# Second attention: GpSimd finishes the rotary of k before it starts that of q

## The chip, the cores and the metric

The kernel runs on one core of a Trainium2 chip. Its time is the device time of one execution in microseconds (us); the runs shown are summed up by their median. TensorE (PE) multiplies matrices, VectorE (DVE) and ScalarE (ACT) do elementwise work and reductions, GpSimd (POOL) does elementwise work beside them, and SyncE (SP) issues the transfers.

## What is computed

A sequence of six blocks on x of 4 x 512 x 256 numbers in float32: mixture of experts, latent attention, mixture of experts, sparse feed-forward, a second attention, sparse feed-forward. The change lies in the second attention. It has 16 heads of width 128 and a batch of 4; each of q and k gets a rotary embedding, and then comes a causal softmax:

```python
x_rot = jnp.concatenate([-x[..., d2:], x[..., :d2]], axis=-1)
return x * cos + x_rot * sin            # rope(x), for q and for k
...
attn = jnp.einsum('bihd,bjhd->bhij', q, k) * scale
attn = jnp.where(causal[None, None], -jnp.inf, attn)
attn = jax.nn.softmax(attn, axis=-1)
o = jnp.einsum('bhij,bjhd->bihd', attn, v).reshape(b, s, N_HEADS * D_K)
return o @ wo.T + bo + residual
```

## The kernel before

Each engine runs its own program in order, and semaphores join them. Function `mha` builds the second attention. Its unit is one head of one batch element: 64 of them, numbered n = 0 to 63 in POOL's order. The heads are pipelined by hand: while step(n) turns the probabilities of head n and multiplies them with the values, the same step computes the scores of head n + 1, applies the rotary to head n + 2 and projects q and k of head n + 3. The order inside a step is written out in `step`, once per engine.

The rotary of one head goes through these hands:

- ScalarE, `take_raw` (L1866), moves projected k and then q from two PSUM banks to the tile `raw` (128 x 2 x 512; index 0 is k, 1 is q).
- SP (L1757) copies `raw` to `swapped` with the two halves of the 128 partitions exchanged: two transfers for k, two for q.
- VectorE, `turn_by` (L1966), multiplies `raw` by `cos` in place, once for k and once for q. It waits for the swap, as it overwrites what the swap reads. Between the two, `step` has other work: the scaling of the probabilities of head n + 1 (`dve_norm`, L1046) and, in the first batch, the splitting of weights (`split`, L1959).
- POOL, `turn` (L1932 to L1939), multiplies `swapped` by `sin` (L1935) and adds it to `raw` (L1939), for k and for q.
- ScalarE, `take_qk` (L1871), rounds k and q to `kT` and `qT`; VectorE, `low_qk` (L1970, L1973), makes their low parts, and both let the next `take_raw` overwrite `raw`.

Behind the cosine of q VectorE takes the last maximum of the scores (L1026), in even heads also the low part of the output (`dve_oT`, L1128, where `u` is even), for which TensorE's output projection waits, then `low_qk`, the other scalings, and the low part of the values (L1977). In the first batch TensorE waits in odd heads for the weights split on L1959 before it projects k. At the end of each batch of 16 heads the next batch's normalised input is turned, and VectorE adds the output to x.

POOL's program for the second attention is `turn` for heads 0 and 1, some statistics of the normalisation, and a loop of `turn` over heads 2 to 63.

Of the kernel before, what the change touches and what calls it, by code (L numbers as in the profile page):

```python
# [1693 lines left out]
def mha(nc, c, name, a, weights, following):  # L1694
# [4 lines left out]
    with ExitStack() as outer:  # L1699
# [43 lines left out]
        with nc.Block() as block:  # L1743
            @block.sync
            def _(sp):
                sp.dma_start(columns[:], w["columns"]).then_inc(s_small, 16)
                for r in range(2):
                    sp.dma_start(bo_rows[r:r + 1, :], w["bo"].rearrange("(o d) -> o d", o=1)).then_inc(s_small, 16)
                sp.dma_start(cos[:], a["rope128"][0]).then_inc(s_small, 16)
                sp.dma_start(sin[:], a["rope128"][1]).then_inc(s_small, 16)  # L1750
                for p in range(PAIRS):
                    weights.load(sp, str(p))
                with sp.Fori(0, B * H) as n:
                    for i in range(2):
                        sp.wait_ge(s_raw, n * 2 + i + 1)
                        for (a0, a1), (b0, b1) in (HALVES, HALVES[::-1]):
                            sp.dma_start(swapped[a0:a1, i, :], raw[b0:b1, i, :]).then_inc(s_swapped[i], 16)  # L1757
# [172 lines left out]
            @block.gpsimd  # L1930
            def _(pool):
                def turn(n):  # L1932
                    for i in range(2):
                        pool.wait_ge(s_swapped[i], n * 32 + 32)
                        pool.tensor_tensor(swapped[:, i, :], swapped[:, i, :], sin[:], ALU.mult).then_inc(s_sin, 1)  # L1935
                    for i in range(2):
                        pool.wait_ge(s_sin, n * 2 + i + 1)
                        pool.wait_ge(s_cos, n * 2 + i + 1)
                        pool.tensor_tensor(raw[:, i, :], raw[:, i, :], swapped[:, i, :], ALU.add).then_inc(s_rot, 1)  # L1939

                ln.pool(pool, 0)
                ln.pool_again(pool, 0)
                pool.wait_ge(ln.ready, 2)
                turn(0)
                turn(1)
                pool.wait_ge(s_rot, 4)
                for b in range(1, B):
                    ln.pool(pool, b)
                for b in range(1, B):
                    ln.pool_again(pool, b)  # L1950
                pool.wait_ge(ln.ready, 2 * B)
                with pool.Fori(2, B * H) as n:
                    turn(n)
# [216 lines left out]
```

## Time and profile before

| what | us |
|---|---|
| median of 3 runs (lowest to highest) | 2399.71 (2399.4 to 2399.96) |
| the profiled execution | 2397.57 |
| its span, first to last instruction | 2395.6 |
| busy: TensorE, VectorE, ScalarE, GpSimd | 2167.9, 1724.0, 1272.2, 722.4 |
| second attention, sine products on POOL (L1935), 128 of them | 166.1 |
| second attention, sums on POOL (L1939), 128 of them | 174.9 |

The second attention lies between some 1389 and 2205 us from the span's start. Times below are microseconds from the start of the span. A row of a timeline has the start, the duration, the engine, the line, the operation, the tiles written and read, their shapes and a count; in square brackets stands the engine's idle time before it and what ended that. A wait of an engine on a port inside an instruction is no idle time in such a view: it is part of the instruction's duration.

### The profile page before, as it was taken

How to read it: one execution, taken by the hardware profiler on the slowest of the kernel's cores; microseconds unless marked ns; L12 is line 12 of the kernel's file. 1: busy time of each engine (PE TensorE's matmuls, PEld its weight loads, DVE VectorE, ACT ScalarE, POOL GpSimd, SP SyncE). 2: the span in 40 equal slices, each digit the busy share in tenths (PEclk: the TensorE clock that was granted, in tenths of full speed). 3: DMA queues.
4: the chain of work that ended last, by engine and by line, in shares of the span. 5: the costliest groups of instructions: out<-in, count | busy, mean ns of one | idle time of the engine just before them, and what ended most of it. 6: DMA issues, size and time to landing. Idle time of an engine off the chain costs nothing. (4 is left out here: it accounts for less than half of the span.)

```text
span 2395.6 us, 38738 instructions
## 1 busy us (share of the span) xinstructions
PE 2167.9 (90%) x13254; PEld 1919.6 (80%) x13254; DVE 1724.0 (72%) x3559; ACT 1272.2 (53%) x2870; POOL 722.4 (30%) x709
## 2 busy tenths in 40 slices
PE   7999978999999997999979768989998998996896
PEld 6888767989898886888858657878887887886686
DVE  6544546878888886544478668888887887886785
ACT  4333245767677774433245336666665666664442
POOL 3100003323223222100034444444443443442344
PEclk9999978989999998999989979999999999999898
DMA  5000120000000002000020021111111221122001
GB/s 181 1 0 0 43 90 12 0 12 0 11 0 0 1 0 99 1 1 0 3 86 1 11 79 45 44 37 45 45 45 37 52 46 36 45 54 66 5 1 36
DMA packets 40391, 76.04 MB, mean 32 GB/s; under 512 B 12482, under 2 KB 19972, under 8 KB 37124
## 3 DMA queue, kind: packets, MB, share of 16 engines
q1 hardware_dynamic: 40260, 74.33, 11.0%
q8 instruction: 77, 1.26, 0.2%
q14 instruction: 54, 0.44, 0.1%
HBM read 34.99 MB, written 2.10 MB: 15 GB/s over the span
## 5 line engine op out<-in xcount | busy, mean ns | idle before, releaser
L1935 POOL TENSOR_TENSOR mha_swapped<-mha_swapped,mha_sin 128x512 f32<-128x512 f32 x128 | 166.1, 1303 | 319.3 <-DMA mha_swapped<-mha_raw 318.8
L512 ACT ACTIVATE moe_silu<-bank 128x512 f32<-128x512 f32 x112 | 67.1, 599 | 322.4 <-PE bank L63 322.4
L593 DVE TENSOR_TENSOR moe_h<-moe_silu,bank 128x512 f32<-128x512 f32 x112 | 77.0, 688 | 199.6 <-ACT moe_silu L512 199.0
L1939 POOL TENSOR_TENSOR mha_raw<-mha_raw,mha_swapped 128x512 f32<-128x512 f32 x128 | 174.9, 1368 | 138.5 <-DVE mha_raw L1966 138.5
L1035 ACT ACTIVATE mha_core_p<-bank,mha_core_neg_max 128x512 f32<-128x512 f32 (+3 forms) x256 | 133.4, 525 | 115.8 <-DVE mha_core_neg_max L1026 115.8
L61 PE MATMUL bank<-moe_xT_hi,moe_w_hi 128*128 128x512 f32 x448 | 181.0, 404 | 0.0
L62 PE MATMUL bank<-moe_xT_lo,moe_w_hi 128*128 128x512 f32 x448 | 179.6, 401 | 0.0
L63 PE MATMUL bank<-moe_xT_hi,moe_lo 128*128 128x512 f32 x448 | 178.5, 398 | 0.0
L1500 POOL TENSOR_TENSOR mla_q_sin<-mla_q,mla_sin 128x128 f32<-128x128 f32 x128 | 56.3, 460 | 353.0 <-ACT mla_q L1428 352.9
L1046 DVE TENSOR_SCALAR mha_core_p<-mha_core_p,mha_core_inv 128x512 f32<-128x512 f32 (+3 forms) x256 | 156.6, 633 | 6.8
L1073 DVE TENSOR_TENSOR mla_core_pT_lo<-bank,mla_core_pT_hi 128x384 fp32r<-128x384 f32 (+1 forms) x192 | 114.9, 599 | 64.2 <-ACT mla_core_pT_hi L1067 63.5
L1035 ACT ACTIVATE mla_core_p<-bank,mla_core_neg_max 128x512 f32<-128x512 f32 (+3 forms) x256 | 134.3, 528 | 48.6 <-DVE mla_core_neg_max L1026 48.5
L1067 ACT ACTIVATE mla_core_pT_hi<-bank 128x384 fp32r<-128x384 f32 (+1 forms) x192 | 101.0, 526 | 95.9 <-PE bank L1059 95.7
L864 POOL TENSOR_TENSOR ffn_h_lo<-ffn_h,ffn_h_hi 128x512 fp32r<-128x512 f32 x64 | 101.3, 1613 | 136.5 <-ACT ffn_h_hi L818 136.5
L61 PE MATMUL bank<-moe_w_hi,moe_h_hi 128*128 128x256 f32 x448 | 129.0, 288 | 5.1 <-DVE moe_h_lo L603 5.1
L1026 DVE TENSOR_REDUCE mla_core_neg_max<-bank 128x1 f32<-128x512 f32 (+3 forms) x256 | 118.6, 484 | 14.4 <-PE bank L1020 8.2
L62 PE MATMUL bank<-moe_lo,moe_h_hi 128*128 128x256 f32 x448 | 126.6, 283 | 0.0
L63 PE MATMUL bank<-moe_w_hi,moe_h_lo 128*128 128x256 f32 x448 | 126.2, 282 | 0.0
L1026 DVE TENSOR_REDUCE mha_core_neg_max<-bank 128x1 f32<-128x512 f32 (+3 forms) x256 | 117.7, 481 | 5.2 <-PE bank L1020 4.2
L1067 ACT ACTIVATE mha_core_pT_hi<-bank 128x384 fp32r<-128x384 f32 (+1 forms) x192 | 94.8, 527 | 49.4 <-PE bank L1059 48.7
L1073 DVE TENSOR_TENSOR mha_core_pT_lo<-bank,mha_core_pT_hi 128x384 fp32r<-128x384 f32 (+1 forms) x192 | 109.7, 594 | 14.0 <-ACT mha_core_pT_hi L1067 12.9
L61 PE MATMUL bank<-mha_xT_hi,mha_w_hi 128*128 128x512 f32 x256 | 107.6, 420 | 10.1 <-DVE mha_lo L1959 5.4
(310 smaller groups left out, 7700.9 us busy)
## 6 DMA issues: line engine op xcount, KB each, us to landing
mha_swapped<-mha_raw SPq DMA_DIRECT2D x256, 128.0 KB, 2.2
mha_nat_nat<-in_L_attn_pairs SPq DMA_DIRECT2D x8, 1024.0 KB, 9.5
moe_nat<-in_L_ffn_tiles SPq DMA_DIRECT2D x4, 1536.0 KB, 12.3
moe_nat<-in_L_ffn_tiles SPq DMA_DIRECT2D x4, 1152.0 KB, 9.3
mla_batch<-mla_down SPq DMA_DIRECT2D x4, 640.0 KB, 3.2
x<-in_L_attn_hidden_states SPq DMA_DIRECT2D x4, 512.0 KB, 7.3
mla_nat_o<-in_L_attn_w_o SPq DMA_DIRECT2D x1, 2048.0 KB, 10.9
ffn_nat_g<-in_L_ffn_w_gate SPq DMA_DIRECT2D x2, 1024.0 KB, 7.8
```

The source lines that it names most:

```text
L61: pe.matmul(out, w[0], x[0], start=start, stop=False, skip_group_check=True)
L62: pe.matmul(out, w[0], x[1], start=False, stop=False, skip_group_check=True)
L63: return pe.matmul(out, w[1], x[0], start=False, stop=stop, skip_group_check=True)
L593: dve.tensor_tensor(h[n % 2][:], silu[n % 2][:], u_bank[n % 2][:], ALU.mult).then_inc(s_h, 1)
L864: pool.tensor_tensor(hs[q][1][:, j, :], h[q][:, j, :], hs[q][0][:, j, :].bitcast(F32), ALU.subtract).then_inc(s_lo, 1)
L1026: last = dve.tensor_reduce(self.neg_max[:, i:i + 1], self.score(i), AX_X, ALU.max, negate=True)
L1035: last = act.activation(self.row(i), self.score(i), ACT.Exp, bias=self.neg_max[:, i:i + 1], scale=1.0, accum_out=self.sum[:, i:i + 1])
L1046: last = dve.tensor_scalar(self.row(i), self.row(i), self.inv[:, i:i + 1], None, ALU.mult)
L1067: act.activation(self.pT[0][:, col:col + width], self.turn_bank[part][:, 0:width], ACT.Copy).then_inc(self.pT_act, 1)
L1073: dve.tensor_tensor(self.pT[1][:, col:col + width], self.turn_bank[part][:, 0:width], self.pT[0][:, col:col + width].bitcast(F32), ALU.sub ...
L1935: pool.tensor_tensor(swapped[:, i, :], swapped[:, i, :], sin[:], ALU.mult).then_inc(s_sin, 1)
L1939: pool.tensor_tensor(raw[:, i, :], raw[:, i, :], swapped[:, i, :], ALU.add).then_inc(s_rot, 1)
```

## The change

The second of two loops in `turn` is dropped, so that the sum stands in the same loop as the sine product. The waits keep their values.

```diff
                     for i in range(2):
                         pool.wait_ge(s_swapped[i], n * 32 + 32)
                         pool.tensor_tensor(swapped[:, i, :], swapped[:, i, :], sin[:], ALU.mult).then_inc(s_sin, 1)
-                    for i in range(2):
                         pool.wait_ge(s_sin, n * 2 + i + 1)
                         pool.wait_ge(s_cos, n * 2 + i + 1)
                         pool.tensor_tensor(raw[:, i, :], raw[:, i, :], swapped[:, i, :], ALU.add).then_inc(s_rot, 1)
```

Before, POOL's order in a head is sine k, sine q, sum k, sum q; after, it is sine k, sum k, sine q, sum q.

## Rows read from the trace of the kernel before

**Rows 1.** Busy time by stretch: from:to, length, PE, PEld, DVE, ACT, POOL, granted clock, DMA

```profile
1445.07:1583.51 138.44, 127.41 (x784) 112.50 (x784) 115.16 (x237) 87.67 (x197) 65.00 (x44) 0.99 0.18 43
...
1640.13:1777.28 137.15, 135.31 (x855) 120.97 (x855) 117.46 (x248) 89.19 (x204) 62.02 (x48) 1.00 0.20 47
...
1838.33:1975.56 137.23, 135.39 (x855) 121.05 (x855) 117.44 (x247) 89.21 (x204) 61.88 (x48) 1.00 0.20 47
...
2031.12:2168.64 137.52, 135.35 (x854) 120.74 (x854) 118.74 (x247) 88.84 (x204) 61.07 (x47) 1.00 0.20 47
```

**Rows 2.** Timeline of VectorE, head n = 26, from the cosine of k

```profile
1731.44 0.71 DVE L1966 TENSOR_TENSOR mha_raw<-mha_raw,mha_cos 128x512 f32<-128x512 f32 x1
...
1732.27 1.62 DVE L1046 TENSOR_SCALAR mha_core_p<-mha_core_p,mha_core_inv 128x512 f32<-128x512 f32 x1
1733.81 0.68 DVE L1966 TENSOR_TENSOR mha_raw<-mha_raw,mha_cos 128x512 f32<-128x512 f32 x1
```

**Rows 3.** Timelines of POOL and ScalarE, head n = 26

```profile
1729.03 2.58 POOL L1935 TENSOR_TENSOR mha_swapped<-mha_swapped,mha_sin 128x512 f32<-128x512 f32 x2 [4.38 <-DMA mha_swapped<-mha_raw]
1732.30 1.30 POOL L1939 TENSOR_TENSOR mha_raw<-mha_raw,mha_swapped 128x512 f32<-128x512 f32 x1 [0.69 <-DVE mha_raw L1966]
1734.63 1.29 POOL L1939 TENSOR_TENSOR mha_raw<-mha_raw,mha_swapped 128x512 f32<-128x512 f32 x1 [1.03 <-DVE mha_raw L1966]
...
1735.96 0.63 ACT L1871 ACTIVATE mha_qT_hi<-mha_raw 128x512 fp32r<-128x512 f32 x1
```

**Rows 4.** Timelines of VectorE and POOL, head n = 27 and VectorE's next cosine of k

```profile
1742.71 0.68 DVE L1966 TENSOR_TENSOR mha_raw<-mha_raw,mha_cos 128x512 f32<-128x512 f32 x1
...
1744.77 1.78 DVE L1966 TENSOR_TENSOR mha_raw<-mha_raw,mha_cos 128x512 f32<-128x512 f32 x1
...
1754.31 1.17 DVE L1966 TENSOR_TENSOR mha_raw<-mha_raw,mha_cos 128x512 f32<-128x512 f32 x1
...
1743.25 1.31 POOL L1935 TENSOR_TENSOR mha_swapped<-mha_swapped,mha_sin 128x512 f32<-128x512 f32 x1 [1.66 <-DMA mha_swapped<-mha_raw]
1744.52 1.48 POOL L1939 TENSOR_TENSOR mha_raw<-mha_raw,mha_swapped 128x512 f32<-128x512 f32 x1
```

**Rows 5.** Timeline of VectorE, cosine of q of n = 29 and of k of n = 30

```profile
1768.38 0.68 DVE L1966 TENSOR_TENSOR mha_raw<-mha_raw,mha_cos 128x512 f32<-128x512 f32 x1
...
1777.28 0.71 DVE L1966 TENSOR_TENSOR mha_raw<-mha_raw,mha_cos 128x512 f32<-128x512 f32 x1
```

**Rows 6.** The tile mha_swapped: what ended idle time before it, us and times

```profile
  DMA mha_swapped<-mha_raw: 318.8, 75
```

**Rows 7.** Timelines of VectorE and TensorE, head n = 32 and the next cosine

```profile
1809.84 1.77 DVE L1966 TENSOR_TENSOR mha_raw<-mha_raw,mha_cos 128x512 f32<-128x512 f32 x1
...
1819.82 0.73 DVE L1966 TENSOR_TENSOR mha_raw<-mha_raw,mha_cos 128x512 f32<-128x512 f32 x1
...
1812.66 0.38 PE L61 MATMUL bank<-mha_w_hi,mha_core_oT_hi 128*128 128x256 f32 x1 [0.63 <-DVE mha_core_oT_lo L1128]
```

**Rows 8.** Timelines of VectorE, POOL, TensorE, first batch, heads n = 9 to 11

```profile
1521.87 0.79 DVE L1966 TENSOR_TENSOR mha_raw<-mha_raw,mha_cos 128x512 f32<-128x512 f32 x1
...
1534.45 0.68 DVE L1966 TENSOR_TENSOR mha_raw<-mha_raw,mha_cos 128x512 f32<-128x512 f32 x1
...
1537.49 0.68 DVE L1966 TENSOR_TENSOR mha_raw<-mha_raw,mha_cos 128x512 f32<-128x512 f32 x1
...
1546.38 0.81 DVE L1966 TENSOR_TENSOR mha_raw<-mha_raw,mha_cos 128x512 f32<-128x512 f32 x1
...
1535.28 2.01 POOL L1939 TENSOR_TENSOR mha_raw<-mha_raw,mha_swapped 128x512 f32<-128x512 f32 x1 [0.89 <-DVE mha_raw L1966]
...
1523.72 0.50 PE L61 MATMUL bank<-mha_xT_hi,mha_w_hi 128*128 128x512 f32 x1 [1.05 <-DVE mha_lo L1959]
```

**Rows 9.** Head n = 6: timeline of TensorE, and busy time of the stretch behind

```profile
1487.93 0.38 PE L61 MATMUL bank<-mha_w_hi,mha_core_oT_hi 128*128 128x256 f32 x1 [1.81 <-DVE mha_core_oT_lo L1128]
...
1489.10:1492.50 3.40, 3.40 (x19) 3.40 (x18) 1.76 (x7) 1.32 (x3) 0.00 (x0) 0.51 0.40 93
```

## The prediction

> **What bounds the kernel now.** I read four views in this order: the busy time by stretch of the second attention, VectorE's and POOL's timelines of single heads, the waits of TensorE, and the waits on the tile that the change reorders. I call the heads n = 0 to 63, by POOL's turn, and x the start of VectorE's cosine product of k.
>
> The stretches [rows 1] run from one x to another: 11 heads of the first batch (n = 3 to 13), then three times 12 heads (n = 18 to 29, 34 to 45, 50 to 61). The reader should see that TensorE is busy for 135.3 to 135.4 of some 137.3 us in each of the latter three: a head costs 11.43 us on the mean there, and TensorE has next to no room.
>
> One ordinary even head, n = 26 [rows 2, 3]: POOL does both sine products back to back (2.58 us), waits for the cosine of k, adds k (1.30), waits for the cosine of q, adds q (1.29). From x to the end of VectorE's cosine of q it is 1734.49 - 1731.44 = 3.05 us, and from there to the next x (1742.71 [rows 4]) 8.22, together 11.27. The scaling of p on line 1046 lasts 1.62 us there and ends 0.29 after POOL's sum of k (1733.60): VectorE stood still while POOL worked. ScalarE takes q at 1735.96, 0.04 after POOL's sum of q ends at 1735.92, so that sum has no slack. Odd ordinary heads look alike: for n = 29, 1769.06 to 1777.28 is 8.22 as well [rows 5].
>
> So in these heads three things end nearly together: TensorE's work, VectorE's chain behind the cosine of q, and POOL's sum of q.
>
> **The change part by part.** No instruction is added or removed; the two small loops become one, so each head's four POOL instructions run sine k, sum k, sine q, sum q. No DMA is moved: SP's queue and POOL's four waits per head stay, but sine q now stands behind the wait of sum k for VectorE's cosine of k.
>
> *Sine q no longer runs ahead of cosine k.* It costs cosine k 0.03 us in an ordinary head (0.71 against 0.68) and 0.49 in one such as n = 28 (1.17) [rows 2, 4]. That comes back.
>
> *Sum k starts no earlier in an ordinary head.* It waits for cosine k: 0.15 us lie between their end and start [rows 2, 3]. It will start at x + 0.83.
>
> *Sine q now follows sum k directly*, and this is the step that sets the sum. The trace of before holds the same pattern by accident. POOL waits 75 times for a swapped half [rows 6]: about once per head for k's, which leaves some 11 heads at which q's came late too. At n = 27 sine q begins at 1743.25, when cosine k is all but done, and sum k follows directly [rows 4]. There cosine q lasts 1.78 us instead of 0.68 and ends at 1746.55, 3.30 after the first of the two POOL instructions began; the second lasts 1.48, so the scaling on line 1046 slipped in between them, but cosine q did not pass the second. With sum k first and sine q second I take the same 3.30: cosine q ends at x + 4.12, against 3.05 now, 1.07 later (0.28 later in late heads, which stand at 1746.55 - 1742.71 = 3.84).
>
> The Trainium skill, page SBUF — State Buffer, section "Who interferes with whom", says that VectorE and GpSimd share one pair of ports, that a VectorE operation with two SBUF inputs or in a two-port mode contends for it, and that the second to issue fully blocks until the first finishes. By that rule cosine q would need its whole 0.68 us after sine q, 0.13 more than I take, and some 60 heads of that would put the time near 2449. The trace agrees on the block but not on that: at n = 27 cosine q ended 0.55 after POOL's end (1746.00).
>
> *What follows cosine q.* Here the heads differ. At the even late head n = 32 the next x came 1819.82 - 1811.61 = 8.21 us after cosine q, as in ordinary heads, and TensorE idled 0.63 us for line 1128, which VectorE runs behind cosine q [rows 7]: the delay passes whole. At the odd n = 27 it was 1754.31 - 1746.55 = 7.76 [rows 4]: there is no line 1128 in odd heads, and 0.46 us of slack absorb a part. So an even head becomes 4.12 + 8.21 = 12.33 us and an odd one 4.12 + 7.76 = 11.88.
>
> The sum for the 36 ordinary heads: 18 x (12.33 + 11.88) = 435.8 us, against 137.15 + 137.23 + 137.52 = 411.9 [rows 1], so +23.9.
>
> The first batch also splits weights on line 1959 [rows 8]. In the even n = 10 sum k begins at x + 0.83 and lasts 2.01, to x + 2.84; sine q behind it ends 1.44 later (as 1744.56 to 1746.00 [rows 4]) and cosine q 0.55 after that, at x + 4.83; with 8.21 that is 13.04, against 11.93 now (1534.45 to 1546.38). An odd head is held by TensorE's wait for line 1959 (1.05 us) and takes 12.58 (1521.87 to 1534.45); the other chain, 4.83 + 7.76 = 12.59, only reaches it. Five even and six odd heads make 140.7 us against 138.4, +2.3. In even heads there TensorE then idles about 1.8 us for line 1128. At n = 6 it idled 1.81 and the granted clock fell to 0.51, the 1.2 GHz level, for 3.40 us [rows 9], which loses at most 1.7. The bounds are none and five such falls (0 and 8.5); I take one, as now: +4.0 for the batch.
>
> The 12 heads around the three batch ends were not costed one by one. Bounds are 0 and 1.07 each; VectorE's cosine q stands ahead of the work that TensorE waits for there too, so I take 1.07, less about 2.1 us for three heads whose cosine q is late or stalled already (as at n = 32 [rows 7]): +10.7. At the start, head 1's sine q was done during a long wait and now falls behind sum k: between 0 and one POOL instruction, I take 1.3. The last two heads: 0.28 + 1.07 = 1.3.
>
> Sum: 23.9 + 4.0 + 10.7 + 1.3 + 1.3 = 41.2 us. The profiled execution took 2397.57 us (span 2395.6 and 2.0 around it); 2438.8 for it, and since the median of the runs lies 2.1 above, **2441 us**, 1.7% slower.
>
> **The rivals.**
>
> *A. VectorE gets the ports first.* If the scaling of line 1046 goes ahead of sum k, cosine q comes between sum k and sine q, on time, but sum q then ends some 1.15 us later (sine q at the earliest after x + 3.05, two instructions of 1.3, against x + 4.46 now). Then the 7.76 behind cosine q become 8.91 in all heads: 3.05 + 8.91 = 11.96, +18.7 for the 36 heads, +2.2, +6.3 and +2 for the rest: **2429**. Against it: line 1046 is recorded 0.03 us before sum k and still lost [rows 2, 3], and nothing ahead of that race changes. The skill's page named above says that issue order decides who blocks; read off the recorded starts this would favour VectorE, and the trace does not bear it out. Chance 0.12.
>
> *B. Not slower: POOL's sine q does not block cosine q.* Place: cosine q beside sine q, in every head. Then sum q ends near x + 0.83 + 3 x 1.29 = x + 4.70, 0.24 late, and the 0.46 us of slack hide it; it decides as long as the sum is late by less than that. Late and stalled heads would fall back to 11.26 (36 x 11.26 = 405.4, -6.5, and -2.1 around the batch ends), the start keeps +1.3: **2392**, 0.3% faster. Against it stand the 1.78 us of cosine q at n = 27 and the 1.77 at n = 32 [rows 4, 7]. Chance 0.05.
>
> *C. The delay passes whole in odd heads too.* All 36 become 12.33 (+32.0), the first batch +10.6, the rest as above: **2456**. For it: ordinary odd heads show 8.22. Against it: the 7.76. Chance 0.12.
>
> *D. The granted clock falls in every even head*, as at n = 6. Some 25 more falls of up to 1.7: **2483**. Against it: 0.63 us of idle brought none at n = 32, and most even heads will idle about 1.1. Chance 0.06.
>
> That the order stays as it was is excluded, since POOL runs its queue in program order; that q's half lands too late to matter is too: sine q begins at x + 2.12, and the late landing came at x + 0.54.
>
> **How the numbers follow.** The forecast has 0.62, the rivals 0.12, 0.05, 0.12 and 0.06, and 0.03 is left for what I do not see. A measurement of this kernel can tell about 0.2% (4.8 us) from no change. Slower by more: the forecast, A, C, D and most of the rest, 0.92; faster by more: B, 0.05; within: 0.03. The range takes in A and C with their rounding, 2426 to 2460, and leaves out B and D; the unknown terms of the forecast alone (falls of the clock, batch ends) give 2430 to 2448.
>
> **What would show it.** In the profile after: cosine q lasts about 1.78 us in nearly all heads, 1.1 over its 0.68; sine q stands 1.48 directly behind sum k; cosine k is back at 0.68 everywhere; even heads near 12.3 us and odd ones near 11.9, with TensorE idle about 1.1 us for line 1128 in even heads. A is shown by a short cosine q and a late sum q; B by a short cosine q beside a running sine q; C by odd heads of 12.3; D by the clock of the stretches. A head of 11.3 us or less would prove the forecast wrong.

## The result, and the profile after

The changed kernel takes 2450.02 us in the median of 4 runs (2448.15 to 2452.48), against 2399.84 for the kernel before: ratio 1.0196, 95% interval 1.0179 to 1.0213 (the ratio is not the quotient of the two medians, which is 1.0209). It is 2% slower.

The head of the page after, with the busy time of each engine:

```profile
span 2450.4 us, 38738 instructions
...
PE 2184.9 (89%) x13254; PEld 1929.9 (79%) x13254; DVE 1778.5 (73%) x3559; ACT 1273.8 (52%) x2870; POOL 729.8 (30%) x709
```

The counts are those of before. VectorE is busy for 54.5 us more, although it does the same work: it stands still inside its instructions. The tile view of the cosine products (now line 1965, as one line was dropped above it) shows in which:

```profile
L1965 DVE TENSOR_TENSOR mha_raw<-mha_raw,mha_cos x128: 680/924/1796, 1400.8 to 2236.8; 128x512 f32<-128x512 f32 x128
```

Shortest, median and longest were 677, 682 and 1783 ns before. Half of the 128 are cosines of q, and nearly all of these are now long. The busy time by stretch, from one cosine of k to another as before [rows 1], with the stretches around the batch ends between them (columns as there):

```profile
1453.50:1594.55 141.05, 126.83 (x781) 110.61 (x781) 124.84 (x238) 89.51 (x197) 66.11 (x44) 1.00 0.18 42
1594.55:1655.81 61.26, 50.71 (x296) 43.80 (x296) 47.77 (x92) 33.95 (x76) 21.41 (x16) 0.94 0.15 35
1655.81:1801.60 145.79, 136.63 (x854) 120.80 (x854) 128.98 (x247) 89.72 (x204) 63.54 (x48) 1.00 0.19 44
1801.60:1866.68 65.08, 51.19 (x297) 44.20 (x296) 47.84 (x91) 34.13 (x76) 21.39 (x16) 0.92 0.15 34
1866.68:2012.27 145.59, 136.62 (x854) 120.80 (x854) 128.85 (x247) 89.72 (x204) 63.58 (x48) 1.00 0.19 44
2012.27:2073.67 61.40, 51.92 (x296) 45.35 (x295) 47.70 (x92) 34.34 (x76) 21.45 (x16) 0.92 0.15 35
2073.67:2219.14 145.47, 136.68 (x857) 121.06 (x856) 128.61 (x248) 89.01 (x204) 63.48 (x48) 1.00 0.19 44
```

The three stretches of 12 heads grew by 8.64, 8.36 and 7.95 us, 24.95 together; the first batch by 2.61. The batch ends were 56.62, 61.05 and 55.56 us long before, and grew by 4.64, 4.03 and 5.84, 14.5 together. TensorE is no longer busy throughout: 136.6 of 145.8.

VectorE's timeline of the even head n = 28 and the odd n = 29, to be held against [rows 2, 5] and the late head of [rows 4]:

```profile
1777.42 0.68 DVE L1965 TENSOR_TENSOR mha_raw<-mha_raw,mha_cos 128x512 f32<-128x512 f32 x1
...
1778.22 1.61 DVE L1046 TENSOR_SCALAR mha_core_p<-mha_core_p,mha_core_inv 128x512 f32<-128x512 f32 x1
1779.75 1.77 DVE L1965 TENSOR_TENSOR mha_raw<-mha_raw,mha_cos 128x512 f32<-128x512 f32 x1
...
1789.73 0.68 DVE L1965 TENSOR_TENSOR mha_raw<-mha_raw,mha_cos 128x512 f32<-128x512 f32 x1
...
1792.06 1.78 DVE L1965 TENSOR_TENSOR mha_raw<-mha_raw,mha_cos 128x512 f32<-128x512 f32 x1
...
1801.60 0.68 DVE L1965 TENSOR_TENSOR mha_raw<-mha_raw,mha_cos 128x512 f32<-128x512 f32 x1
```

POOL's timeline of n = 28:

```profile
1778.25 1.29 POOL L1938 TENSOR_TENSOR mha_raw<-mha_raw,mha_swapped 128x512 f32<-128x512 f32 x1 [1.48 <-DVE mha_raw L1965]
1779.49 1.48 POOL L1935 TENSOR_TENSOR mha_swapped<-mha_swapped,mha_sin 128x512 f32<-128x512 f32 x1
1781.67 1.27 POOL L1938 TENSOR_TENSOR mha_raw<-mha_raw,mha_swapped 128x512 f32<-128x512 f32 x1 [0.70 <-DVE mha_raw L1965]
```

And TensorE's wait in that head:

```profile
1782.57 0.38 PE L61 MATMUL bank<-mha_w_hi,mha_core_oT_hi 128*128 128x256 f32 x1 [0.89 <-DVE mha_core_oT_lo L1128]
```

The reader is to see the pattern of the accident at n = 27 [rows 4] in every head: sine q runs 1.48 us right behind sum k, cosine q begins 0.26 after sine q and ends 0.55 after it. From cosine k's start to cosine q's end it is 1781.52 - 1777.42 = 4.10 us. The even head takes 12.31 us (1777.42 to 1789.73), the odd one 11.87 (1789.73 to 1801.60). TensorE waits 0.89 us for line 1128 in the even one. Cosine k is back at 0.68.

At a batch end something more is held up. VectorE, POOL and TensorE at n = 31:

```profile
1822.16 1.76 DVE L1965 TENSOR_TENSOR mha_raw<-mha_raw,mha_cos 128x512 f32<-128x512 f32 x1
1823.85 2.35 DVE L294 TENSOR_TENSOR mha_xT_lo<-mha_xT_whole,mha_xT_hi 128x512 fp32r<-128x512 f32 x2
```

```profile
1824.07 1.58 POOL L1938 TENSOR_TENSOR mha_raw<-mha_raw,mha_swapped 128x512 f32<-128x512 f32 x1 [0.69 <-DVE mha_raw L1965]
```

```profile
1826.25 0.51 PE L61 MATMUL bank<-mha_xT_hi,mha_w_hi 128*128 128x512 f32 x1 [3.06 <-DVE mha_xT_lo L294]
```

And VectorE at the same place before:

```profile
1798.01 2.03 DVE L294 TENSOR_TENSOR mha_xT_lo<-mha_xT_whole,mha_xT_hi 128x512 fp32r<-128x512 f32 x2 [0.54 <-ACT mha_xT_hi L288]
```

The low part of the turned input (line 294, two instructions) reads two tiles of SBUF. It met the sum of q before the change too. Now it lasts 2.35 us instead of 2.03, and that sum 1.58 instead of 1.27. TensorE goes on behind the pair at x + 6.40 instead of x + 5.61 (x is the start of VectorE's cosine of k), so 0.79 later. Its wait there is 3.06 us; before it was 0.95.

The larger cost comes behind that wait, in the granted clock. Busy time of the 3.40 us behind it, after and before (columns as in [rows 1]):

```profile
1826.25:1829.65 3.40, 3.40 (x11) 2.69 (x12) 2.21 (x7) 2.29 (x5) 0.00 (x0) 0.70 0.00 0
...
1800.09:1803.49 3.40, 3.04 (x12) 2.17 (x12) 2.21 (x7) 2.74 (x8) 0.00 (x0) 1.00 0.00 0
```

From TensorE's return to the next x it is 8.88 us here, against 7.68 before. At n = 47 TensorE also returns at x + 6.40, after a wait of 1.75 us; the clock behind it was 1.00, and that piece took 7.69. Heads 15 and 31 grew by 1.96 and 1.99 us, and head 47 by 0.78. The mean clock of the first two ends (0.94, 0.92) is that of before: there a fall had come ahead of the wait (0.54 in 1792.62:1796.02 at the second end), and TensorE waited behind it in any case.

The third end lost its time in its last head, n = 49, which grew from 12.98 to 16.72 us. TensorE waits there for VectorE's addition of the output to x, 2.23 us instead of 1.12. The stretch behind that wait, after and before:

```profile
2066.37:2069.77 3.40, 3.40 (x14) 2.98 (x14) 1.09 (x2) 1.09 (x2) 1.27 (x1) 0.53 0.34 78
...
2026.47:2029.87 3.40, 3.40 (x25) 3.14 (x25) 2.17 (x4) 1.53 (x3) 2.58 (x2) 1.00 0.34 78
```

Not all of the difference of the two profiled executions is the change's. The first cosine begins at 1400.8 instead of 1393.7, which is 7.1 us ahead of any changed instruction. For one, in the latent attention the granted clock was at 0.82 on the mean in this stretch of the execution after, against 1.00 in the like stretch of before:

```profile
759.00:797.00 38.00, 35.30 (x215) 32.37 (x216) 26.74 (x66) 20.99 (x55) 9.37 (x16) 0.82 0.00 0
```

In the ten kernels below the first cosine began between 1390.0 and 1401.9. From the first to the last cosine the second attention grew from 792.4 to 836.0 us, by 43.6. Behind the last cosine another 4.1 us were added: TensorE's wait for a scaling of p there was 4.12 us instead of 3.07, and the granted clock was 0.50 in the 3.40 us behind it, against 1.00 before.

### The profile page after: what moved, and what is told of

It is laid out like the page before. It is cut to its first block and busy times, and to the rows that moved or that the text cites. A ratio compares the mean times of both kernels' runs of the same rounds, so it can differ in the third digit from the quotient of the medians.

```text
span 2450.4 us, 38738 instructions
## 1 busy us (share of the span) xinstructions
PE 2184.9 (89%) x13254; PEld 1929.9 (79%) x13254; DVE 1778.5 (73%) x3559; ACT 1273.8 (52%) x2870; POOL 729.8 (30%) x709
## 3 DMA queue, kind: packets, MB, share of 16 engines
q1 hardware_dynamic: 40260, 74.33, 10.7%
## 5 line engine op out<-in xcount | busy, mean ns | idle before, releaser
L1935 POOL TENSOR_TENSOR mha_swapped<-mha_swapped,mha_sin 128x512 f32<-128x512 f32 x128 | 177.9, 1390 | 304.5 <-DMA mha_swapped<-mha_raw 304.2
L1965 DVE TENSOR_TENSOR mha_raw<-mha_raw,mha_cos 128x512 f32<-128x512 f32 x128 | 156.2, 1221 | 6.8 <-DMA mha_swapped<-mha_raw 6.8
L1059 PE MATMUL bank<-ident,mha_core_p 128*128 128x128 f32 x640 | 103.7, 291 | 29.8 <-DVE mha_core_p L1046 20.1
```

The lines of the kernel that those rows point to most:

```text
L1059: last = pe.transpose(self.turn_bank[part][:, col + (i - j) * P:col + (i - j + 1) * P], self.row(i)[:, j * P:(j + 1) * P], self.c.ident[:])
L1965: dve.tensor_tensor(raw[:, i, :], raw[:, i, :], cos[:], ALU.mult).then_inc(s_cos, 1)
```

## The experiments

x is again the start of VectorE's cosine of k. All times of heads are medians over n = 18 to 29, from the starts of the cosines of k in each timeline; "12 heads" is the length of that stretch. Each ratio is to the kernel before on the same chip. The edits are to the changed kernel, those of e5 and e9 to the kernel before.

| kernel | median us | ratio (95% interval) | 12 heads | even, odd |
|---|---|---|---|---|
| before | 2399.84 | 1 | 137.15 | 11.48, 11.27 |
| after | 2450.02 | 1.0196 (1.0179 to 1.0213) | 145.79 | 12.31, 11.88 |
| e1, sine q on one column | 2386.64 | 0.9937 (0.9915 to 0.9959) | 134.92 | 11.22, 11.26 |
| e2, sine q on half | 2415.35 | 1.0064 (1.0041 to 1.0086) | 138.46 | 11.76, 11.31 |
| e3, sine q after cosine q | 2443.23 | 1.0177 (1.0149 to 1.0204) | 145.10 | 12.10, 12.09 |
| e4, old order at batch ends | 2431.09 | 1.0120 (1.0094 to 1.0145) | 145.09 | 12.31, 11.87 |
| e5, cosine q early, old order | 2413.97 | 1.0050 (1.0035 to 1.0064) | 135.56 | 11.11, 11.27 |
| e6, sine q in two halves | 2430.82 | 1.0117 (1.0100 to 1.0135) | 142.26 | 11.86, 11.85 |
| e7, cosine q early, new order | 2429.86 | 1.0126 (1.0107 to 1.0146) | 139.45 | 11.60, 11.57 |
| e8, line 1128 ahead of cosine q | 2438.66 | 1.0158 (1.0143 to 1.0174) | 143.53 | 11.90, 11.86 |
| e9, cosine q early in batches 2 to 4 | 2392.75 | 0.9968 (0.9956 to 0.9980) | 136.12 | 11.27, 11.28 |
| e10, short pause before sum k | 2443.64 | 1.0194 (1.0175 to 1.0212) | 142.53 | 11.89, 11.87 |

### e1: is it the work of sine q?

```diff
-   pool.tensor_tensor(swapped[:, i, :], swapped[:, i, :], sin[:], ALU.mult).then_inc(s_sin, 1)
+   some = slice(0, (S, 1)[i])
+   pool.tensor_tensor(swapped[:, i, some], swapped[:, i, some], sin[:, some], ALU.mult).then_inc(s_sin, 1)
```

> The changed order, with the sine product of q cut to its first column (the other 511 columns are left out); every wait stays. Theory (POOL's sine q holds VectorE's cosine of q): cosine q is back at 0.68 us and ends some 3.0 us after the cosine of k began; even and odd heads take about 11.26 us, none is late; 2385 to 2400 us in all. Rival (the order of the waits costs by itself, whatever POOL computes): heads stay at 12.3 and 11.9 and the time at 2450.

VectorE and POOL at one head:

```profile
1661.94 0.68 DVE L1966 TENSOR_TENSOR mha_raw<-mha_raw,mha_cos 128x512 f32<-128x512 f32 x1
```

```profile
1661.69 0.37 POOL L1936 TENSOR_TENSOR mha_swapped<-mha_swapped,mha_sin 128x1 f32<-128x1 f32 x1
```

With the order and every wait in place, cosine q lasts 0.68 us and the heads fall to 11.22 and 11.26. So the order of the waits costs nothing by itself; the work of sine q at that place does.

### e2: half the work

```diff
-   pool.tensor_tensor(swapped[:, i, :], swapped[:, i, :], sin[:], ALU.mult).then_inc(s_sin, 1)
+   some = slice(0, (S, S // 2)[i])
+   pool.tensor_tensor(swapped[:, i, some], swapped[:, i, some], sin[:, some], ALU.mult).then_inc(s_sin, 1)
```

> The changed order, with the sine product of q on 256 of its 512 columns (the other half is left out). Theory: sine q takes 0.65 us, cosine q ends some 3.45 us after the cosine of k began, which costs an even head its whole delay (3.45 + 8.21 = 11.7) and an odd one nothing, as its 0.46 us of slack hold (11.26): about 2413 us (2408 to 2418). Rival (a delay passes whole in odd heads too): odd heads of 11.7 as well and some 2421. Rival (all or nothing, such as a missed turn at the ports): 2450.

```profile
1658.65 1.22 DVE L1966 TENSOR_TENSOR mha_raw<-mha_raw,mha_cos 128x512 f32<-128x512 f32 x1
```

```profile
1658.40 0.92 POOL L1936 TENSOR_TENSOR mha_swapped<-mha_swapped,mha_sin 128x256 f32<-128x256 f32 x1
```

Cosine q (first fence) again ends 0.55 us after POOL's instruction (second fence), and so 0.56 earlier than in the changed kernel. The even heads are at 11.76 and the odd ones at 11.31. Cosine q ends at x + 3.55, 0.5 us later than in an ordinary head of before, which took 11.27: that delay passes whole in even heads and almost not in odd ones, as the slack of 0.46 would have it; the time of 2415 fits the theory's 2413 and not the rival's 2421.

### e3: sine q after cosine q

```diff
    pool.wait_ge(s_swapped[i], n * 32 + 32)
+   if i:
+       pool.wait_ge(s_cos, n * 2 + 2)
```

> The changed order, and POOL waits for VectorE's cosine of q ahead of the sine product of q, so that the two cannot meet; nothing is left out. Theory (two ends count, cosine q for line 1128 and the sum of q for ScalarE): cosine q lasts 0.68 and is on time, the sum of q ends 1.3 us later than before the change, and all heads take about 3.0 + 7.76 + 1.3 = 12.1 us, even and odd alike: 2435 to 2450 us. Rival (only the late cosine of q cost time): even heads fall back to 11.3 and the time to 2400 to 2410.

```profile
1673.50 0.68 DVE L1967 TENSOR_TENSOR mha_raw<-mha_raw,mha_cos 128x512 f32<-128x512 f32 x1
```

```profile
1674.26 1.30 POOL L1937 TENSOR_TENSOR mha_swapped<-mha_swapped,mha_sin 128x512 f32<-128x512 f32 x1 [0.96 <-DVE mha_raw L1967]
1675.64 1.29 POOL L1940 TENSOR_TENSOR mha_raw<-mha_raw,mha_swapped 128x512 f32<-128x512 f32 x1
```

Cosine q is short and on time, yet the heads take 12.1 us: now the sum of q ends at x + 5.76 instead of 4.48. So two ends count, cosine q and the sum of q, and avoiding the block alone gives back next to nothing.

### e4: the old order around the batch ends

```diff
...
-   with pool.Fori(2, B * H) as n:
+   start = 2
+   for edge in range(1, B):
+       with pool.Fori(start, edge * H - 2) as n:
+           turn(n)
+       with pool.Fori(edge * H - 2, edge * H + 2) as n:
+           turn_old(n)
+       start = edge * H + 2
+   with pool.Fori(start, B * H) as n:
        turn(n)
```

The function `turn_old`, not shown, is `turn` as it was before the change.

> The changed order, but with the old order for the twelve heads around the three batch ends (14 to 17, 30 to 33, 46 to 49); nothing is left out. Theory: the stretches there, 61.3, 65.1 and 61.4 us after the change, fall back to about 56.6, 61 and 55.6, and the time to about 2436 us (2432 to 2440). Rival (the batch ends absorb the delay and their extra time was this execution's clock): stretches stay, 2446 to 2452 us.

The three stretches took 56.77, 62.79 and 55.84 us, 12.3 less than after the change, so that cost belongs to the order of the four heads at each end. At n = 49 TensorE waited 1.16 us, the clock behind was 1.00, and the head took 13.00. At n = 31 it waited 1.99 us, and the clock behind was 0.70 again. The time fell further than that, to 2431. In the last segment, n = 50 to 61, the heads took 11.93 and 11.89 in the new order. VectorE and POOL at n = 54:

```profile
2107.74 0.68 DVE L1981 TENSOR_TENSOR mha_raw<-mha_raw,mha_cos 128x512 f32<-128x512 f32 x1
...
2108.53 0.49 DVE L1046 TENSOR_SCALAR mha_core_p<-mha_core_p,mha_core_inv 128x512 f32<-128x512 f32 x1
2108.93 1.78 DVE L1981 TENSOR_TENSOR mha_raw<-mha_raw,mha_cos 128x512 f32<-128x512 f32 x1
```

```profile
2108.64 1.53 POOL L1938 TENSOR_TENSOR mha_raw<-mha_raw,mha_swapped 128x512 f32<-128x512 f32 x1 [1.76 <-DVE mha_raw L1981]
2110.12 1.76 POOL L1935 TENSOR_TENSOR mha_swapped<-mha_swapped,mha_sin 128x512 f32<-128x512 f32 x1
```

Here the scaling on line 1046 ran ahead of sum k (0.49 us instead of 1.61), cosine q was held by sum k alone and ended at x + 2.97, and sine q was held by cosine q. This is rival A of the prediction. Sum k came 0.22 us after the end of cosine k there, and 0.15 after it everywhere else. Why it came later in that segment stays open.

### e5: cosine q moved ahead, POOL in the old order

```diff
     turn_by(n + 2, 0)
+    turn_by(n + 2, 1)
...
-    turn_by(n + 2, 1)
```

> The kernel before (POOL: both sine products, then both sums), with VectorE's cosine of q moved directly behind the cosine of k, ahead of the scaling on line 1046 and the weights split. Theory: sine q no longer meets cosine q, and cosine q ends 1.3 us after the cosine of k began, so that neither a late half of q nor line 1128 is behind anything; the sum of q ends near 4.1 us after it (4.46 before); all heads take the 11.2 to 11.3 us of TensorE's work: 2385 to 2397 us, 0.3 to 0.6% faster than before. Rival (the scaling on line 1046 then stands behind both of POOL's sums): heads of 11.5 or more and 2400 to 2420.

The theory fell, in one place. The 12 heads became shorter, as expected (135.56 for 137.15), but the first batch grew from 138.44 to 158.45 us, and the kernel is 0.5% slower than before. VectorE and POOL in an even head there:

```profile
1556.17 1.28 DVE L1966 TENSOR_TENSOR mha_raw<-mha_raw,mha_cos 128x512 f32<-128x512 f32 x2
1557.36 2.19 DVE L1959 TENSOR_TENSOR mha_lo<-mha_nat_nat,mha_w_hi 128x896 fp32r<-128x896 f32 x1
```

```profile
1556.99 3.69 POOL L1939 TENSOR_TENSOR mha_raw<-mha_raw,mha_swapped 128x512 f32<-128x512 f32 x2 [2.12 <-DVE mha_raw L1966]
```

The same instruction in the like head of before:

```profile
1535.05 1.09 DVE L1959 TENSOR_TENSOR mha_lo<-mha_nat_nat,mha_w_hi 128x896 fp32r<-128x896 f32 x1
```

The weights split on line 1959, which TensorE needs in odd heads, used to run ahead of POOL's sums. Behind two cosines it meets sum k, and lasts 2.19 us instead of 1.09. Removing one collision had made another. Not all of the 20 us is that collision alone: in four of the eleven heads the mean granted clock was 0.88 or 0.89, and these took 14.55 to 15.79 us, against 13.05 to 14.25 in the others, at 1.00. The time lies in the rival's range, but not by the rival's way: the 12 heads are at 11.11 and 11.27.

### e6 to e8: one piece at a time

e6 issues sine q as two instructions of 256 columns; e7 is the changed order with e5's move; e8 moves `dve_oT` (line 1128) ahead of cosine q.

> The changed order, with the sine product of q issued as two instructions of 256 columns each; nothing is left out. Theory (a VectorE instruction that waits gets the ports when the POOL instruction ahead of it ends): cosine q waits for the first half alone and ends near 3.45 us after the cosine of k began, the sum of q some 0.5 us later than that would allow; heads of about 11.7 us, even and odd, 2425 to 2440 us. Rival (POOL keeps the ports as long as it has instructions queued): cosine q ends at 4.1 as after the change, 2450.

```profile
1748.95 1.22 DVE L1967 TENSOR_TENSOR mha_raw<-mha_raw,mha_cos 128x512 f32<-128x512 f32 x1
```

Cosine q passed between the halves and ended at x + 3.54. So POOL keeps the ports for one instruction and not for its queue. The sum of q is then late by itself (x + 5.50), and the heads take 11.86.

> The changed order on POOL, with VectorE's cosine of q moved directly behind the cosine of k. Theory: cosine q ends 1.3 us after the cosine of k began, and what is left of the change's cost is a sum of q that ends some 0.9 us later than before: heads of about 11.7 us, even and odd alike, 2415 to 2435 us. Rival (the late cosine of q was the whole cost): 11.3 us and 2400 or less.

Cosine q ends at x + 1.29 and the sum of q at x + 5.25; heads of 11.6 us as the theory had it. So with no late cosine of q at all, 0.1 to 0.3 us per head of the change's cost remain, through the sum; against e5, which has the same early cosine and the old order, it is 3.9 us per 12 heads. Its first batch grew to 154 us, as in e5.

> The changed order, with VectorE's low part of the output (dve_oT) moved ahead of the cosine of q, where it runs while POOL works on sine q; nothing is left out. Theory (even heads lose more than odd ones because TensorE waits for that instruction behind cosine q): TensorE's wait for it goes, even heads fall from 12.3 to the 11.9 of the odd ones, and the time to about 2437 us (2432 to 2443). Rival (even heads are longer because of their longer projection): they stay at 12.3 and the time at 2450.

```profile
1746.27 0.74 DVE L1128 SCALAR_TENSOR_TENSOR mha_core_oT_lo<-bank,mha_columns,mha_core_oT_hi 128x512 fp32r<-128x512 f32 x1
1746.93 1.12 DVE L1965 TENSOR_TENSOR mha_raw<-mha_raw,mha_cos 128x512 f32<-128x512 f32 x1
```

Line 1128 reads one tile from PSUM and one from SBUF and runs at its usual 0.74 us while POOL works on sine q. Even heads fall to 11.90, the odd ones' 11.86. That shows why the same delay cost even heads more.

### e9: a version that beats both

```diff
     turn_by(n + 2, 0)
+    if not first:
+        turn_by(n + 2, 1)
...
-    if left > 2:
+    if left > 2 and first:
         turn_by(n + 2, 1)
```

> The kernel before, with VectorE's cosine of q directly behind the cosine of k in batches 2 to 4 alone; the first batch keeps the old place, behind the weights split on line 1959. Theory (the early cosine of q saved 1.6 to 2.2 us per 12 heads and some 3 at the batch ends, and lost its 20 us in the first batch, where the split then stood behind POOL's sums): the first batch is back at 138 us, the rest as with the early cosine: 2390 to 2396 us, 0.3% faster than before. Rival (the gain there was that execution's): no change within 0.2%.

The kernel before with this edit takes 2392.75 us, ratio 0.9968. The first batch is at 137.16 us and the three stretches of 12 heads at 136.12, 135.36 and 135.12, 5.3 us less than before in sum. The gain of 0.3% is small, but clear of the noise.

### e10: who comes first

```diff
+   pause = sb("pause", [P, 8])
...
    pool.wait_ge(s_cos, n * 2 + i + 1)
+   if i == 0:
+       pool.tensor_tensor(pause[:], sin[:, 0:8], sin[:, 0:8], ALU.mult)
```

> The changed order, with a POOL instruction of 8 columns between the wait for the cosine of k and the sum of k; nothing is left out. Theory (POOL wins the ports from the scaling on line 1046 by less than 0.1 us; where it loses, as in the last heads of the kernel with the old order at the batch ends, cosine q ends on time and the sum of q late): the scaling goes first in nearly all heads, cosine q ends near x + 3.0, and even and odd heads take 11.9 us alike: about 2440 us (2434 to 2446). Rival (the race is decided by something else than the order of arrival): even heads stay at 12.3 and the time is 2450 to 2456.

VectorE and POOL at one head:

```profile
1745.79 0.52 DVE L1046 TENSOR_SCALAR mha_core_p<-mha_core_p,mha_core_inv 128x512 f32<-128x512 f32 x1
1746.23 1.78 DVE L1968 TENSOR_TENSOR mha_raw<-mha_raw,mha_cos 128x512 f32<-128x512 f32 x1
```

```profile
1745.83 0.20 POOL L1940 TENSOR_TENSOR mha_pause<-mha_sin 128x8 f32<-128x8 f32 x1 [1.69 <-DVE mha_raw L1968]
1745.98 1.48 POOL L1941 TENSOR_TENSOR mha_raw<-mha_raw,mha_swapped 128x512 f32<-128x512 f32 x1
```

A pause of 0.2 us on POOL turns the order of the scaling and sum k in all twelve heads, and even and odd heads take 11.9 us alike. Little came of it in the ratio (1.0194, against 1.0196 for the changed kernel), as the first batch grew from 141.05 to 148.42. TensorE's wait for line 1128 in its even heads rose from 1.61 to 1.77 us, and the granted clock fell behind it, as in the stretch after that wait at n = 10:

```profile
1552.90:1556.30 3.40, 3.40 (x21) 3.40 (x21) 2.49 (x8) 2.06 (x4) 0.08 (x1) 0.63 0.16 37
```

Four of the five even heads there took 14.5 to 14.7 us, the other 13.2.

## Why the prediction was right, and what it mis-sized

**The mechanism held.** It was that sine q, right behind sum k, holds VectorE's cosine of q at the ports that the two engines share. Cosine q was put at x + 4.12 and came at 4.10; even heads at 12.33 and came at 12.31; odd heads at 11.88 and came at 11.87. e1 shows that the cause is POOL's work and not the order of waits, e2 that the cost grows with it, and e6 that a waiting VectorE instruction passes at the end of the next POOL instruction. The estimate by the Trainium skill's page SBUF — State Buffer, section "Who interferes with whom", had cosine q need its whole 0.68 us after POOL's end; the trace after shows 0.55 in head after head, and does not agree with that. That its 2449 us lies near the measured time is therefore chance. Two signs came out otherwise than put: TensorE idles 0.89 us for line 1128 in even heads, not 1.1, and cosine k is not back at 0.68 at n = 27 and 43.

**The 36 ordinary heads** were put at +23.9 us and cost 24.95. One of the late pieces was not foreseen: at n = 27 and 43 sine k itself came late, and cosine k lasted 1.34 and 1.15. These heads took 12.51 and 12.35 us, together 1.1 more than other odd ones, which is the miss.

**The first batch** was put at +4.0, with one fall of the granted clock; it cost 2.6, with none. TensorE's waits there were 1.61 us, not 1.8. Even heads took 13.05 (forecast 13.04), odd ones 12.64 (12.59).

**The batch ends are the term that was mis-sized:** +10.7 forecast, +14.5 measured. The prediction let cosine q's delay of 1.07 pass on there and put further falls of the granted clock at nothing in that term. The delay did pass, or less of it (heads 14, 30 and 46 grew by 1.12, 1.05 and 1.02, head 47 by 0.78). What is over lies in heads 15, 31 and 49, which grew by 1.96, 1.99 and 3.74; in each the clock was lower behind a longer wait of TensorE, where it was 1.00 before. e4 gave back 12.3 of the 14.5. These are single executions, and the length of one wait does not decide it: behind 1.99 us the clock in e4 was 1.00 at the first end and 0.70 at the second. What decides it stays open.

**The last two heads** were put at +1.3. From the last stretch to TensorE's first instruction in the block behind (2219.14 to 2272.24, and 2168.64 to 2218.23 before) it was +3.5: 1.05 as a longer wait, and again a lower clock behind it. The start was put at +1.3, and the time from the first cosine to that of n = 3 grew by 1.3.

**The rest of the difference** to the 2441 us forecast lies mostly outside the second attention. Of the 54.8 us between the two profiled spans 46.9 are in it, where 41.2 were forecast; 7.1 had arisen before the first cosine and 0.8 came behind it, in blocks that no kernel here edits. The medians differ by 50.2; how these split the other runs don't show.

**The rivals.** A did not happen in the changed kernel but is real: e4's last heads and all of e10's go that way, at 11.9 us per head where 11.96 was worked out. The race that decides it is won by less than 0.1 us. B is excluded by the long cosines of q, C by the odd heads of 11.87 and by e2. D did not happen in the ordinary heads (clock 1.00); its mechanism appeared at the batch ends and the last heads, and in e10's first batch.

## What to carry to other kernels

Before reordering instructions on POOL, list what VectorE runs beside each of them with two SBUF operands or as a scaling from SBUF to SBUF: the two serialise, and the delay goes to whatever waits for VectorE. A late instance in the trace of before (here a late transfer that made the same order by accident) priced the heads of this change to within 0.02 us. And a collision that is removed in one place is often moved to the next pair: follow VectorE's queue two instructions further, in each kind of head. Where a wait of TensorE grows, read the granted clock behind it in the trace after: here it made the batch ends the worst-sized term.

## What was not expected of the hardware

- An instruction of VectorE held by POOL ends sooner after POOL's end than its own length: 0.55 us for a cosine of 0.68 and 0.29 for a scaling that takes 0.49 with hardly a wait.
- The recorded start of an instruction does not tell who has the ports: line 1046 is recorded 0.03 us before sum k at n = 28 and still waits for it, while at a lead of 0.11 in e4 it goes first.
- TensorE's waits of 1.61 us left the granted clock at 1.00 in the five even heads of the first batch after the change; waits of 1.77 us in e10 were followed by the lower level (1.2 GHz) in four of five, at some 1.4 us per head. Yet a wait of 3.07 us in the last heads of the kernel before left it at 1.00, so the length of one wait does not tell.
- The stretch ahead of the second attention, the same in all kernels, differed by up to 12 us between executions.
